# Second attention by half chunks of 256 tokens, and softmax sums of chunks 4 to 7 on GpSimd

### What is the reference?

```python
# layer 0, per sequence of 4096 tokens, 1024 features
x = layernorm(x + softmax(causal(x@Wq @ (x@Wk).T / sqrt(128))) @ (x@Wv) @ Wo)
x = layernorm(x + x + gated_experts(x))          # low rank, 2 of 8 experts per sequence
# layer 1: attention without softmax, decayed by distance
A = (x@W_Q) @ (x@W_K).T                          # W_Q, W_K: 1024 x 1024
A = A * where(t >= s, 0.99 ** (t - s), 0)
x = layernorm(x + reshape((A @ (x@W_V)).swap(-2, -1)))
h = silu(x@wg.T / 127) * (x@wu.T / 127)          # int32 weights, 3072 hidden
x = layernorm(x + h @ (wd.T / 127))
```

### Which lines change?

Each chunk of the second attention is handled as two halves of 256 tokens. The products A are computed within a half only. T groups bring the state to the middle of the chunk with the first two token tiles (copied to bf16 in `Sh`), and new U groups bring it to the end with the last two. The first half of O uses `Sp`, the second `Sh`. V comes first in a chunk, then Q and T alternate, then A and O, with a U group beside each. The additions that sum the exponentials of softmax chunks 4 to 7 go from VectorE to GpSimd, placed in between its loads. Buffers, the loads' waits and all place numbers are set anew to fit.

```diff
-B_EARLY = (0, 7, 32, 50)
-B_LATE = (-5, 29, 62, 104)
+B_EARLY = (-2, 9, 31, 44)
+B_LATE = (-1, 33, 64, 102)
...
-    if g >= 16:
-        return keys + [("VAO"[(g - 16) // 4], n, g % 4)]
-    if g % 2 == 0:
-        return keys + [("Q", n, g // 2)]
-    return keys + ([("T", n - 1, g // 2)] if n else [])
+    if g < 4:
+        return keys + [("V", n, g)]
+    if g >= 20:
+        return keys + [("AO"[(g - 20) // 4], n, g % 4)] + ([("U", n, g - 20)] if n < NW - 1 else [])
+    m = (g - 4) // 2
+    return keys + [("T" if g % 2 else "Q", n, m)]
...
# TensorE, A
+                    q1 = 256 * (i // 2 + 1)
                     for m in range(NCH):
-                        mm = t.matmul(bank[:, 128 * i:512], x2T[n % 2][:, m, 128 * i:128 * (i + 1)],
-                                      QmT[:, m, 128 * i:512], start=(m == 0), stop=(m == 7))
+                        mm = t.matmul(bank[:, 128 * i:q1], x2T[n % 2][:, m, 128 * i:128 * (i + 1)],
+                                      QmT[:, m, 128 * i:q1], start=(m == 0), stop=(m == 7))
# TensorE, O
-                    if n:
-                        if c == 0:
-                            t.wait_ge(sp_sb, 8 * n)
-                        for ch in range(NCH):
-                            t.matmul(bank[:], Sp[:, ch, 128 * c:128 * (c + 1)], QmT[:, ch, :],
-                                     start=(ch == 0), stop=False)
-                    if c == 0:
+                    if c == 0:
+                        t.wait_ge(sh_sb, 8 * (n + 1))
+                        if n:
                             t.wait_ge(sp_sb, 8 * n)
                         r_ring.wait_emptied(t, *[(kd, n, i) for kd in "VA" for i in range(4)])
-                    for i in range(4):
-                        mm = t.matmul(bank[:, 128 * i:512], Vp[i][:, 128 * c:128 * (c + 1)],
-                                      AT[i][:, 128 * i:512], start=(n == 0 and i == 0), stop=(i == 3))
+                    for half in range(2):
+                        q0 = 256 * half
+                        state = (Sp, Sh)[half]
+                        if n or half:
+                            for ch in range(NCH):
+                                t.matmul(bank[:, q0:q0 + 256], state[:, ch, 128 * c:128 * (c + 1)],
+                                         QmT[:, ch, q0:q0 + 256], start=(ch == 0), stop=False)
+                        for i in (2 * half, 2 * half + 1):
+                            mm = t.matmul(bank[:, 128 * i:q0 + 256], Vp[i][:, 128 * c:128 * (c + 1)],
+                                          AT[i][:, 128 * i:q0 + 256], start=(n == 0 and i == 0),
+                                          stop=(i % 2 == 1))
# TensorE, T and U
-                    for i in range(4):
+                    for i in ((0, 1) if kind == "T" else (2, 3)):
                         mm = t.matmul(bank[:], x2[n % 2][i][:, 128 * m:128 * (m + 1)], Vp[i],
-                                      start=(i == 0), stop=(i == 3))
+                                      start=(i % 2 == 0), stop=(i % 2 == 1))
...
# ScalarE, beside T and Q places
+                if 0 <= n < NW and 4 <= g < 20 and g % 2:
                     m = (g - 4) // 2
-                    r_ring.wait_emptied(s, ("T", n - 1, m))
-                    s.activation(Sp[:, m, :], Tst[:, m, :], AF.Copy, scale=G512).then_inc(sp_sb, 1)
+                    r_ring.wait_emptied(s, ("T", n, m))
+                    s.activation(Sh[:, m, :], Tst[:, m, :], AF.Copy).then_inc(sh_sb, 1)
# ScalarE, at the first eight places of a chunk
+                    s.activation(Sp[:, g, :], Tst[:, g, :], AF.Copy, scale=G512).then_inc(sp_sb, 1)
...
# VectorE, evictions
+                elif kind == "U":
+                    m = key[2]
+                    r_ring.wait_filled(v, key)
+                    v.wait_ge(sh_sb, 8 * n + m + 1)
+                    r_ring.empties(v.tensor_tensor(Tst[:, m, :], Tst[:, m, :], bank[:], OP.add), key)
...
# VectorE -> GpSimd, sums of softmax chunks 4 to 7
-                        v.tensor_tensor(a, a, pr[:, q0:512], OP.add).then_inc(acc_sb, 1)
+                        g.tensor_tensor(a, a, pr[:, q0:512], OP.add).then_inc(acc_sb, 1)
```

More of the change, by code:

```diff
@@ L35 @@
 R0 = 96
-B_EARLY = (0, 7, 32, 50)
-D_EARLY = (5, 10, 44, 57)
-B_LATE = (-5, 29, 62, 104)
-D_LATE = (28, 62, 102, 152)
-P_EARLY = (1, 2, 7, 10, 24, 32, 42, 45, 47)
-P_LATE = (-14, -12, -5, 15, 21, 24, 52, 53, 59, 92, 93, 98)
+B_EARLY = (-2, 9, 31, 44)
+D_EARLY = (8, 12, 39, 57)
+B_LATE = (-1, 33, 64, 102)
+D_LATE = (28, 61, 95, 150)
+P_EARLY = (0, 2, 8, 13, 24, 30, 37, 39, 43)
+P_LATE = (-14, -12, -7, 15, 21, 24, 49, 52, 61, 94, 95, 98)
 BEGIN = B_EARLY + tuple(R0 + i for i in B_LATE)
@@ L84, in pv_done @@
     return next(p for p in range(NP) if (w + 1, 1) in steps_at(p))
-WO = (-42, -41, -38, -37, -36, -35, -33, -32)
+WO = (-42, -41, -38, -37, -37, -33, -32, -32)
 LN1 = -31
 MID = -21
-BS = (-20, -19, -18, -17, -12, -12, -11, -10)
-LN2 = (-14, -8)
-LN3 = (-27, -21, -15, -12)
+BS = (-20, -19, -18, -17, -12, -12, -11, -8)
+LN2 = (-14, -7)
+LN3 = (-23, -20, -15, -11)
 LN3_0 = tuple(NP + i for i in LN3)
[L95 to L104, removed]
+LN3_H = ((14, 24), (5, 17), (6, 20))
+WO_0 = (30, 30, 31, 32, 33, 35, 37, 37)
+LN1_0 = (32, 39)
+X1_0 = 46
+GATES = 41
+MID_0 = 52
+BS_0 = (57, 59, 59, 66, 69, 70, 73, 74)
+LN2_0 = (67, 81)
+X2_0 = (88, 92)
+M_AT = (44, 45, 49, 51, 53, 54, 57, 58, 60, 67, 68, 69, 71, 75, 77, 81)
 def base(w):
@@ L284, in build_F @@
         x2 = [[at(o_x2 + 8 * KB * i + 2 * KB * j, 2 * KB) for j in range(4)] for i in range(2)]
-        xTw += [at(o_x2 + 8 * KB * i, 8 * KB).rearrange("p (c f) -> p c f", c=8) for i in range(2)] + xTw + xTw
+        xTw += [at(o_x2 + 8 * KB * i, 8 * KB).rearrange("p (c f) -> p c f", c=8) for i in range(2)] + xTw + 3 * [xTw[1]]
+        xTw = xTw[:8]
         o_x2T = take(16 * KB)
@@ L299, in build_F @@
         Sp = at(o_qm + 16 * KB, 8 * KB).rearrange("p (c f) -> p c f", c=8)
+        Sh = at(o_x, 8 * KB).rearrange("p (c f) -> p c f", c=8)
         o_T = take(16 * KB)
@@ L325, in res_tile @@
             return (sb[0], sb[1], sa[0], sa[1])[f] if f < 4 else sb[f % 2]
-        o_pair = ([o_x + 4 * KB * i for i in (0, 1, 2, 3, 8, 4, 5, 6, 7, 9, 10, 11)] + [o_x0 + 4 * KB * i for i in range(4)]
-                  + [o_x1 + 4 * KB * i for i in (2, 3, 4, 0, 1)] + [o_wv1, o_wv1 + 4 * KB])
+        o_pair = ([o_x + 4 * KB * i for i in (2, 3, 8, 4, 5, 6, 7, 9, 10, 11)] + [o_x0 + 4 * KB * i for i in range(4)]
+                  + [o_x1 + 4 * KB * i for i in (2, 3, 4)] + [o_wv1, o_wv1 + 4 * KB]
+                  + [o_x1, o_x1 + 4 * KB, o_x, o_x + 4 * KB])
         wg_s = [at(o, 2 * KB) for o in o_pair] + [at(o_acc, 2 * KB)]
@@ L396, in build_F @@
         idx_sb, gm_sb, bsel_sb = map(sem, ("idx_sb", "gm_sb", "bsel_sb"))
-        sp_sb = sem("sp_sb")
+        sp_sb, sh_sb = sem("sp_sb"), sem("sh_sb")
         x1T_ld, x2T_ld = map(sem, ("x1T_ld", "x2T_ld"))
@@ L574, in group @@
                     m = key[2]
[L575 to L580, removed]
+                    if n == 0 and m == 0:
+                        r_ring.wait_emptied(t, *[("M", i) for i in range(16)])
                     for ch in range(NCH):
@@ L587, in group @@
                         t.wait_ge(ld_wv1, 16)
+                        r_ring.wait_emptied(t, *[("X2", f) for f in range(8)])
+                    if n and i == 0:
+                        t.wait_ge(x2T_ld, 64 * n)
                     for ch in range(NCH):
@@ L611, in group @@
                 else:
                     m = key[2]
-                    for i in range(4):
+                    if m == 0:
+                        r_ring.wait_emptied(t, *[("V", n, i) for i in ((0, 1) if kind == "T" else (2, 3))])
+                    for i in ((0, 1) if kind == "T" else (2, 3)):
                         mm = t.matmul(bank[:], x2[n % 2][i][:, 128 * m:128 * (m + 1)], Vp[i],
-                                      start=(i == 0), stop=(i == 3))
+                                      start=(i % 2 == 0), stop=(i % 2 == 1))
@@ L720, in x2_tile @@
                 if w >= 2 and j == 0:
-                    r_ring.wait_filled(s, ("T", w - 2, 7))
+                    r_ring.wait_filled(s, ("U", w - 2, 7))
                     s.wait_ge(x2_st, 64 * (w - 1))
@@ L768, in act_prog @@
                 n, g = divmod(p - R0, NG)
-                if 1 <= n < NW and 4 <= g < 20 and g % 2 == 0:
+                if 1 <= n < NW and g < 8:
+                    if g == 0:
+                        r_ring.wait_filled(s, ("O", n - 1, 3))
+                    r_ring.wait_emptied(s, ("U", n - 1, g))
+                    s.activation(Sp[:, g, :], Tst[:, g, :], AF.Copy, scale=G512).then_inc(sp_sb, 1)
+                if 0 <= n < NW and 4 <= g < 20 and g % 2:
                     m = (g - 4) // 2
-                    r_ring.wait_emptied(s, ("T", n - 1, m))
-                    s.activation(Sp[:, m, :], Tst[:, m, :], AF.Copy, scale=G512).then_inc(sp_sb, 1)
+                    r_ring.wait_emptied(s, ("T", n, m))
```

(53 more changed lines are left out.)

### What does the profiler show before the change?

How to read it: one execution, slowest core, us unless ns; L and a number is a source line. 1 busy time by engine, 2 the same in 40 slices (tenths; PEclk the granted TensorE clock), 3 DMA queues, 4 the chain that set the end, 5 groups by cost and what they waited for, 6 DMA issues and landing times.

```text
span 1074.2 us, 15861 instructions; the slowest of 8 cores (1061.2 to 1074.2 us)
## 1 busy us (share of the span) xinstructions
PE 1018.4 (95%) x5190; PEld 482.5 (45%) x5190; DVE 483.9 (45%) x890; ACT 413.3 (38%) x671; POOL 49.0 (5%) x70
## 2 busy tenths in 40 slices
PE   3789979899999999999999999999999999999997
PEld 1444435345444444444544444444444444444443
DVE  0142758495775869574552234233222324322222
ACT  1454455565655555545351132142312323221111
POOL 3002000000000000001302010000000000000000
PEclk8878999999999999999999999999999999999999
DMA  9939684915242943438999965231112111210001
GB/s 189 184 99 148 109 157 65 191 40 139 78 96 86 187 123 89 128 94 134 217 181 191 167 107 127 79 95 52 50 59 79 34 46 40 79 40 1 1 31 68
DMA packets 121634, 109.58 MB, mean 102 GB/s; under 512 B 79699, under 2 KB 96084, under 8 KB 121556
## 3 DMA queue, kind: packets, MB, share of 16 engines
q1 hardware_dynamic: 99684, 69.23, 25.2%
q0 software_dynamic: 21872, 39.34, 22.5%
HBM read 97.56 MB, written 25.17 MB: 114 GB/s over the span
## 4 chain that ended last, share of the span: by engine, by line
PE 84%; DVE 5%; issue 4%; DMA 3%; ACT 2%; SPq 1%; DVEq 0%; ACTq 0%
PE pb L666 31%; PE pb L678 15%; PE pb L582 9%; PE pb L614 4%; PE pb L604 4%; PE pb L589 3%; PE pb L570 3%; PE pb L458 2%; PE pb L470 2%; PE pb L418 2%; DVE st L842 2%; DMA arena<-xT 2%; PE pb L596 2%; PE pb L609 1%; PE pb L540 1%
## 5 line engine op out<-in xcount | busy, mean ns | idle before, releaser
L666 PE MATMUL pb<-arena 128*128 128x512 bf16 x1536 | 332.2, 379 | 0.0
L666 PEld LDWEIGHTS pb<-arena 128*128 128x128 bf16 x1536 | 150.2, 98 | 181.1
L678 PE MATMUL pb<-arena 128*128 128x512 bf16 x768 | 166.4, 379 | 0.0
L1091 DVE SCALAR_TENSOR_TENSOR arena<-pb,arena 128x512 bf16<-128x512 f32 x96 | 65.9, 691 | 222.8 <-PE pb L666 187.2
L815 ACT ACTIVATE arena<-pb 128x512 bf16<-128x512 f32 x96 | 56.5, 597 | 216.4 <-PE pb L666 216.3
L582 PE MATMUL pb<-arena 128*128 128x512 bf16 x512 | 122.1, 382 | 7.9 <-DMA arena<-arena 4.3
L678 PEld LDWEIGHTS pb<-arena 128*128 128x128 bf16 x768 | 75.1, 98 | 90.6
L842 DVE BATCH_NORM_STATS2 st<-arena 128x6 f32<-128x512 f32 x160 | 102.9, 685 | 9.4 <-DVE arena L958 1.9
L758 ACT ACTIVATE arena<-pb 128x512 bf16<-128x512 f32 (+2 forms) x144 | 79.1, 558 | 29.8 <-PE pb L458 22.0
L582 PEld LDWEIGHTS pb<-arena 128*128 128x128 bf16 x512 | 49.8, 98 | 67.4 <-issue 9.7
L1052 DVE TENSOR_TENSOR arena<-arena 128x512 f32<-128x512 f32 (+3 forms) x100 | 65.3, 653 | 22.9 <-ACT arena L758 21.2
(11 more groups left out here) (127 smaller groups left out, 874.9 us busy)
## 6 DMA issues: line engine op xcount, KB each, us to landing
arena<-x SPq DMA_DIRECT2D x7, 2048.0 KB, 9.2
arena<-wgu POOLq DMA_DIRECT2D x23, 512.0 KB, 16.2
x2d<-arena SPq DMA_DIRECT2D x32, 256.0 KB, 2.5
y<-arena SPq DMA_DIRECT2D x15, 512.0 KB, 2.9
arena<-xT POOLq DMA_DIRECT2D x7, 1024.0 KB, 30.6
arena<-wdT POOLq DMA_DIRECT2D x3, 2048.0 KB, 33.9
od<-arena SPq DMA_DIRECT2D x32, 128.0 KB
arena<-od SPq DMA_DIRECT2D x16, 256.0 KB, 5.0
```

Source lines behind the costliest of these rows:

```text
L666: mm = t.matmul(bank[:], wsb[:, ch, :], x3T[q % 2][:, ch, :], start=(ch == 0), stop=(ch == 7))
L678: mm = t.matmul(bank[:], hs[h][:, 128 * j:128 * (j + 1)], wd_blk[h // 8][:, h % 8, 512 * half:512 * (half + 1)], start=(h == 0), stop=(h = ...
L1091: v.scalar_tensor_tensor(hs[h], pb[2 * (h % 4) + 1][:], INV127, hs[h], OP.mult, OP.mult).then_inc(hs_sb, 1)
```

### How fast was the old version?

| quantity | value |
|---|---|
| time, median of 3 | 1073.4 us (1073.07 to 1074.17) |
| profiled execution, its own time | 1075.78 us |
| its span, slowest core | 1074.2 us |
| TensorE busy | 1018.4 us (95%) |
| VectorE busy | 483.9 us (45%) |
| ScalarE busy | 413.3 us (38%) |
| GpSimd busy | 49.0 us (5%) |

### What happened to the run time?

The edit cost 1.4% of the run time.

With the change the kernel takes 1088.8 us (median of 4, 1086.0 to 1092.7) against 1073.8 us in the same comparison: a ratio of 1.0145, interval 1.0098 to 1.0192. It is slower by about 15 us. Some executions fall into a slower state of the chip, one of the four of the kernel before with 1243.6 us; medians here are over all executions, ratios and intervals over the fast ones alone.

A forecast was written before the change was run, and what follows sets the result against it. TensorE was taken to set the pace: about 13.5 us fewer matmuls, against 4 to 8 us of new waits, gave 1065 us, 8.4 us less, range 1056 to 1073 us.

The forecast's parts named there:

- Matmul columns saved: TensorE, second attention: 20.4 us of A and O columns removed, 3.4 and 3.4 us of state matmuls added, about 13.5 us less.
- Splitting the state product: State product in O on TensorE: splitting doubles its instructions and keeps its columns; no time was added for it.
- Removed matmul columns should come back as time: Changed stretches: TensorE sets the pace, busy 58.60 and 58.67 of 60 us, so removed columns return unless new waits eat them.
- The waits, taken as 4 to 8 us: New TensorE waits in the second attention: 0.5 to 1 us per chunk, 4 to 8 us in all, against the saving.
- The named mechanisms: O waits for A's last eviction, A for the last Q; T/U groups take 0.43 us TensorE, 0.69 VectorE, three banks.
- The way to the slower side: Short groups and GpSimd's sums make TensorE wait over 2.2 us per chunk, giving 1078 us; chance of slower 0.12.
- VectorE gives up the sums and gains about as much: VectorE in that stretch: loses 49.2 us of sums and gains about as much in evictions.
- The sums on GpSimd off the path: Softmax sums on GpSimd: some 2 us per step and four exponential tiles of slack, so expected off the path; unpriced.
- The feed-forward stage: Stage after the second attention: it should not move.

### Why was the prediction wrong?

It said 1065 us, in a range of 1056 to 1073, with a chance of 0.12 for slower. The kernel took 1088.8 us against 1073.8.

**The main cause.** Splitting the second attention in halves takes matmuls out of TensorE's list, adds 64 state evictions of 0.68 us to VectorE (120 in place of 56), and leaves groups so short (0.43 us of TensorE for an eviction of 0.68) that three PSUM banks don't bridge the other work that stands ahead of an eviction. TensorE then waits for banks: on one core its gaps in chunks 1 to 7 grew from 7.6 to 28.7 us. Four runs show it. With whole chunks again, all else kept, the stage up to the last O took 446.1 us in place of 456.3, with 13.6 us more of matmul columns in it, and the gaps fell to 12.6 us. With the A products computed as wide as before, 13.6 us more of matmuls, the ratio to before was 1.0137 instead of 1.0145, and chunks 2 to 6 kept their lengths within 0.2 us. With the state evictions cut to 64 columns and TensorE's work unchanged, it fell to 1.0061. With 65 us of sums given back to VectorE it rose to 1.0335. The new order of the groups and the new place numbers are a second cause: with whole chunks they cost the stage 11.5 us.

**Matmul columns saved: right.** The sum was 20.4 us off and 6.8 us on, about 13.5 us less, and the columns in the trace come to 13.6 us less. Splitting the state product was taken at no cost, and that held: its matmuls of 256 columns start 109 ns apart, those of 512 columns started 216 ns apart. TensorE's busy time shows less of it, 6.9 us on core 5 between M's end and O7 (426.8 to 419.9): the pipelined end of the last matmul ahead of a gap, some 0.16 us, counts as busy, and the gaps in chunks 1 to 7 went from 17 to 46. (The 11.7 us between the two pages compare two cores with different granted clocks, 0.983 and 0.992.)

**"Removed matmul columns should come back as time": this step failed.** It rested on averages over 60 us: VectorE busy 42 to 45 us, TensorE 58.6. Inside them lies a stretch of 15 us, read on core 5, with VectorE busy 14.38 and TensorE 14.51, both at their limit. A's columns came out of stretches where TensorE then waited, there and in the chunks where VectorE wasn't full, and were worth almost nothing: computing A as wide as before gives them all back for 1.9 us on one core.

**The waits, taken as 4 to 8 us: the mis-sized term.** The waiting came to some 28 us: on one core the stage grew by 14.3 us with 13.6 us fewer matmul columns in it. Of this 21 us show as gaps. The pipelined ends ahead of 29 more gaps hide about 5 us, and the granted clock, which was 0.84 in the mean from 506 to 516 us, just after a wait of 2.6 us, about 1.6. The named mechanisms were partly the right ones: T and U groups of 0.43 us against evictions of 0.69 on three banks; the first A waiting for the last Q cost 0.9 us in all, O waiting for the last A 0.5, and O waiting for ScalarE's copy of the state 1.2. What was missing is what stands ahead of the evictions on VectorE: the output, expert and layer norm work, 2 us and more in one piece, put at the places of the late chunk where A, U and O also are. The way to the slower side was named, with more than 2.2 us of waits per chunk and 1078 us; it was nearer to what happened than the forecast, and still too small.

**The new order and place numbers: a term put at nothing.** The forecast had no price for them. With whole chunks and the sums on GpSimd, the stage up to the last O took 434.6 us with the old order and places and 446.1 with the new ones, at the same matmul columns. How this divides between order, buffers and places was not tried. With the halves kept and only the old place numbers put back the kernel took 1106.5 us, so the new numbers are the better ones for halves.

**"VectorE gives up the sums and gains about as much": right in sum, of no use.** VectorE's busy time went from 483.9 to 458.7 us. What counts is when it is busy.

**The sums on GpSimd off the path: right.** Each took 1.16 us against 0.69, and the trace puts no wait of TensorE or ScalarE down to GpSimd on any core. Moved alone they made the kernel faster, ratio 0.9967 (0.9949 to 0.9985). On the elementwise add the Trainium skill (GPSIMD Engine Reference, section 3.1, Elementwise) has GpSimd at 1.96 times VectorE's time for 2048 float32 elements; here it is 1156/685 = 1.69 at 512. The slower adds also touched VectorE a little. The layer norm's small product of mean and scale has both inputs in SBUF; groups by shape, before and then after:

```profile
L972 DVE SCALAR_TENSOR_TENSOR nb<-mv,rs 128x2 f32<-128x2 f32 x24 | 3.7, 156 | 16.1 <-ACT rs L691 16.1
L994 DVE SCALAR_TENSOR_TENSOR nb<-mv,rs 128x2 f32<-128x2 f32 x24 | 4.4, 183 | 15.4 <-ACT rs L702 15.1
```

The longest of the 24 took 161 ns on core 5 before. After, the three that overlapped an add took 254, 310 and 472 ns, the longest of them ending at 229.50 us and the add at 229.49; with the sums moved alone there were five, up to 528 ns. The same page's Key points warn of contention on the SBUF interfaces that GpSimd shares with VectorE, for VectorE instructions with two SBUF inputs, and the trace agrees. The cost was 0.7 us. VectorE's large instructions that ran beside adds have one input in PSUM or only one input, and were not slowed: the eviction with a second operand in SBUF took 740 ns before and 744 after, bn_stats 685 in both.

**The feed-forward stage: almost right.** It was said not to move. It took the same 504 us, but on core 7, the slowest, it started 1.8 us late for want of its input. In the run with whole chunks this wait was 11.9 us and took the total to 1090.0 us, though the stage ran 10 us faster than after up to the last O. From the store of the last x2 tile to the first feed-forward matmul 50.9 us passed there, where 48.3 (before) and 49.9 (after) had been enough on the same core; so this limit lay close behind, and would have taken part of a gain as well. The last x2 tile has to move ahead too.

**What stays open.** About 19 us of gaps remained with short evictions. How they divide between VectorE's layer norm work, ScalarE's tiles and its extra state copies (64 of 0.63 us) was not tried, nor whether other place numbers would let the halves pay.

### What carries over to other kernels?

Work taken off the busiest engine came back as time only where it did not then wait for another in-order engine, so look at windows of 10 to 20 us around the change and not at the stage's average. A group here was as long as the longer of its matmuls and its eviction, plus whatever stood ahead of the eviction; halving the matmuls and keeping the eviction moves the limit. When a change has several parts, price each by itself: up to the last O, on one core, the sums on GpSimd gained 7.4 us (3.6 in the kernel's time), the new order and places lost 11.5, and the halves lost another 10.2.

### What did the runs show of the hardware?

A DMA transpose on SyncE's queue took between 1.3 and 17.6 us from one to the next of the same size while the DMA engines were full (DMA share 0.98 to 1.09 between 540 and 580 us in the run with whole chunks); four of them in a row ahead of a stage are a risk that the median doesn't show. And when TensorE stood idle for several us the granted clock fell to its lower level, 1.2 GHz, for a while: in the windows of that run it was 0.57 from 570 to 580 us, which holds most of the 11.86 us of waiting, and 0.75 from 580 to 590, after work had begun again. An instruction of VectorE with both inputs in SBUF took up to three times as long beside an add on GpSimd (161 ns at most before, 472 and 528 ns beside one).
